# An expert feed-forward stage: first weights in contiguous stationary tiles, second weights in eight rows of 1 KB a partition

## The chip, the cores and the metric
The kernel runs on one core of one Trainium2 chip. The metric is the device time of one execution in microseconds (us). Engines: TensorE (PE; its weight loads are shown as PEld), VectorE (DVE), ScalarE (ACT), GpSimd (POOL) and SyncE (SP), which only issues transfers.

## What is computed
The input x is (4, 512, 256), 2048 tokens of 256 values in float32. Four blocks follow each other, each added to x: attention against a context, a mixture of experts, attention in a band, and a choice of adapters. The change is in the second:

```
logits = xf @ Wg                                   # 2048 x 8
top_vals, top_idx = jax.lax.top_k(logits, 2)
comb = einsum(one_hot(top_idx), softmax(top_vals)) * alpha
for e in range(8):
    hdn = layernorm(xf, ln_w[e], ln_b[e])
    a = gelu(hdn @ fc1_w[e] + fc1_b[e])            # 256 -> 1024
    y = a @ fc2_w[e] + fc2_b[e]                    # 1024 -> 256
    out = out + y * comb[:, e:e + 1]
```

## The kernel before
`program` (L1843) runs `norm_inputs` and `attention` for the first attention, then `norm_inputs`, `gates` and `experts` for the mixture, then the second attention and the adapters. Each of these is a block that ends in a barrier of all engines. On each engine the instructions run in the order in which they are written, and semaphores tie the engines to each other.

`send_tables` (L1827) runs on SyncE in the first `norm_inputs`. It writes a table in DRAM, `small_rows`, with one row of 268 values for each expert and partition (1024 rows): eight values of the first bias, two scales, two offsets and the whole second bias. The first bias is one transfer of 1024 runs of eight words (L1830). Three transfers behind it fill `sent_rows` with tokens (L1840).

`gates` (L1076) finds the two experts of each token and sorts tokens into blocks of 256 of the same expert. There are 23 blocks: block j below 8 belongs to expert j, blocks 8 to 22 take what is over, and their expert is known only at run time. VectorE works out `g.owner`, for each of the 15 surplus blocks the table row 128 x expert + partition, as the last thing it does (L1203), one small operation after another with a wait on each.

`experts` (L1220) first scatters the tokens (GpSimd, L1304, 32 indirect transfers), then works block by block. For block j TensorE turns the token rows (`turn`, L1384), VectorE scales and shifts them (`scale_t`, L1343, with values of the small rows), TensorE makes 8 hidden steps (`hidden`, L1395, each 2 matmuls in float32, which the profile shows as 4 instructions), ScalarE applies gelu (L1324), TensorE makes 8 output steps (`output`, L1408, 4 instructions each), and VectorE adds the second bias (L1352). TensorE's order is hidden step n, output step n - 2, and after the fifth hidden step of a block and the output step beside it the turning of the next block. So the last two output steps of a block stand behind the first hidden steps of the next.

The weights lie in `g.w1` and `g.w2`, two buffers each. The first weights of a partition are two rows of 1024 values, and hidden step s takes the columns s, s + 8, s + 16 and so on (`raw1`, L1246), so the stationary operand steps over eight words. Partition p then holds hidden unit 8p + s, and the second weights of partition p are the eight rows 8p to 8p + 7, 8 KB in one piece. For blocks 0 to 7 SyncE loads them with plain transfers (L166, L169, L172, for block j + 2 once block j is through with the buffer), then the token rows (L1258). For blocks 8 to 22 GpSimd does it with three indirect transfers a block, in this order: first weights when the hidden steps of block j - 2 are done (L1294), second weights when its output steps are done (L1296), small rows (L1299).

At the end GpSimd gathers the results of the tokens (L1313, 32 indirect transfers of 128 rows of 1 KB), and VectorE adds them to x (L1364, L1368).

Of the kernel before, what the change touches and what calls it, by code (L numbers as in the profile page):

```python
# [5 lines left out]
F32 = mybir.dt.float32  # L6
F32R = mybir.dt.float32r
ALU = mybir.AluOpType
# [3 lines left out]
P = 128  # L12
D = 256
KD = D // P
# [12 lines left out]
E = 8  # L27
F = 1024
NF = F // P
# [3 lines left out]
NBLOCK = (2 * TOK + E * (BLOCK - 1)) // BLOCK  # L33
OVER = NBLOCK - E
SMALL = NF + 2 * KD + D
TABLE_DMAS = 3 + E + 3
U32 = mybir.dt.uint32


# [69 lines left out]
class Experts:  # L109
# [3 lines left out]
    def __init__(self, nc, sb, psum, sem, a):  # L113
        self.u = sb("g_u", [P, NT, D], F32)
        self.weight, self.slot = sb("g_weight", [P, 2, NT], F32), sb("g_slot", [P, 2, NT], U32)
        self.owner = sb("g_owner", [P, OVER], U32)
        self.root_u = sb("g_root_u", [P, NT], F32)
        self.wg, self.alpha = sb("g_wg", [P, KD, E], F32), sb("g_alpha", [P, E], F32)

        self.wg_halves = sb("g_wg_halves", [P, KD, 2, E], F32R)  # L120
        self.logit_ps = psum("g_logit_ps", [P, BANK], F32)

        self.w1, self.w2 = sb("g_w1", [P, 2, KD * F], F32), sb("g_w2", [P, 2, NF * D], F32)
        self.small = sb("g_small", [P, 4, SMALL], F32)
        self.w1_dram = a["L0_ffn_fc1_w"].rearrange("e (p k) f -> (e p) (k f)", k=KD)
        self.w2_dram = a["L0_ffn_fc2_w"].rearrange("e (p j) d -> (e p) (j d)", j=NF)
        self.small_dram, self.sent, self.made = a["small"], a["sent"], a["made"]
        self.small_loads = sem("g_small_loads")
        self.w1_loaded, self.w2_loaded = ([sem(f"g_{n}_loaded{i}") for i in range(2)] for n in ("w1", "w2"))
        self.small_loaded = [sem(f"g_small_loaded{i}") for i in range(4)]  # L130

        self.w1_fetched, self.w2_fetched = ([sem(f"g_{n}_fetched{i}") for i in range(2)] for n in ("w1", "w2"))
        self.small_fetched = [sem(f"g_small_fetched{i}") for i in range(4)]
# [19 lines left out]
    def wait_w2(self, eng, j):  # L153
        if j < E:
            eng.wait_ge(self.w2_loaded[j % 2], 16 * (j // 2 + 1))
        else:
            eng.wait_ge(self.w2_fetched[j % 2], 16 * ((j - E) // 2 + 1))

    def wait_small(self, eng, j):
        if j < E:  # L160
# [5 lines left out]
        sp.dma_start(self.w1[:, e % 2, :], self.w1_dram[P * e:P * e + P, :]).then_inc(self.w1_loaded[e % 2], 16)  # L166

    def load_w2(self, sp, e):
        sp.dma_start(self.w2[:, e % 2, :], self.w2_dram[P * e:P * e + P, :]).then_inc(self.w2_loaded[e % 2], 16)  # L169

    def load_small(self, sp, e):
        sp.dma_start(self.small[:, e % 4, :], self.small_dram[P * e:P * e + P, :]).then_inc(self.small_loaded[e % 4], 16)  # L172
# [1 line left out]
    def load(self, sp, a, tables_ready):  # L174
# [3 lines left out]
            .then_inc(self.small_loads, 16)  # L178
        sp.wait_ge(tables_ready, TABLE_DMAS * 16)
        for e in range(2):  # L180
# [895 lines left out]
def gates(nc, m, g):  # L1076

    with ExitStack() as ctx:
        sb = lambda n, s, d: ctx.enter_context(nc.sbuf_tensor(f"gate_{n}", s, d))
# [11 lines left out]
        turn, lane = sb("turn", [P, OVER], F32), sb("lane", [P, 1], F32)  # L1091
# [1 line left out]
            sb("ends", [P, E], F32), sb("starts", [P, E], F32), sb("base", [P, E], F32)  # L1093
        shift, early, offset = sb("shift", [P, NT, E], F32), sb("early", [P, NT, E], F32), sb("offset", [P, NT, E], F32)
        slot_f = sb("slot_f", [P, 2, NT], F32)
        passed, owner, owner_row = sb("passed", [P, OVER, E], F32), sb("owner", [P, OVER], F32), sb("owner_row", [P, OVER], F32)
        rank_ps = ctx.enter_context(nc.psum_tensor("gate_rank", [P, BANK], F32))
        iota_ready, tri_ready, dve_step = sem("iota_ready"), sem("tri_ready"), sem("dve_step")
        gap_ready, ex_ready, taken_ready, ranked = sem("gap_ready"), sem("ex_ready"), sem("taken_ready"), sem("ranked")
# [1 line left out]
        with nc.Block() as block:  # L1101
# [23 lines left out]
            def _(dve):  # L1125
                chain = Chain(dve, dve_step)

                def step(instruction):
                    chain.inc(instruction)
                    chain.wait()  # L1130
# [69 lines left out]
                step(dve.tensor_tensor(passed[:, :, :], ended, at_turn, ALU.is_le))  # L1200
                step(dve.tensor_reduce(owner[:, :], passed[:, :, :], AX.X, ALU.add))
                step(dve.tensor_scalar(owner_row[:, :], owner[:, :], float(E - 1), float(P), ALU.min, ALU.mult))
                step(dve.tensor_scalar(g.owner[:, :], owner_row[:, :], lane[:, 0:1], None, ALU.add))  # L1203

            @block.tensor
            def _(pe):
# [13 lines left out]
def experts(nc, m, g):  # L1220
# [4 lines left out]
    with ExitStack() as ctx:  # L1225
        sb = lambda n, s, d: ctx.enter_context(nc.sbuf_tensor(f"ex_{n}", s, d))
# [16 lines left out]
        gathered = [sem(f"gathered{b}") for b in range(B)]  # L1243
        x_half, x_added = sem("x_half"), sem("x_added")

        raw1 = g.w1[:, :, :].rearrange("p a (k n j) -> p a k j n", k=KD, j=NF)  # L1246
        raw2 = g.w2[:, :, :].rearrange("p a (j d) -> p a j d", d=D)

        back = [t[:, :, :].rearrange("p a (t d) -> p (a t) d", d=D) for t in (g.w1, g.w2)]
# [1 line left out]
        with nc.Block() as block:  # L1251
# [35 lines left out]
            @block.gpsimd  # L1287
            def _(pool):
                def fetch(j):

                    index = bass.IndirectOffsetOnAxis(ap=g.owner[:, j - E:j - E + 1], axis=0)
                    par = j % 2
                    pool.wait_ge(h_done, NF * (j - 1))
                    pool.indirect_dma_start(g.w1[:, par, :], None, g.w1_dram, index).then_inc(g.w1_fetched[par], 16)  # L1294
                    pool.wait_ge(o_done, NF * (j - 1))
                    pool.indirect_dma_start(g.w2[:, par, :], None, g.w2_dram, index).then_inc(g.w2_fetched[par], 16)  # L1296

                    pool.wait_ge(y_ready, j - 3)
                    pool.indirect_dma_start(g.small[:, j % 4, :], None, g.small_dram, index) \  # L1299
                        .then_inc(g.small_fetched[j % 4], 16)  # L1300

                for t in range(NT):
                    for choice in range(2):
                        pool.indirect_dma_start(g.sent, bass.IndirectOffsetOnAxis(ap=g.slot[:, choice, t:t + 1], axis=0),  # L1304
                                                g.u[:, t, :], None).then_inc(scattered, 16)
                for j in range(NBLOCK):
                    if E <= j + 2 < NBLOCK:
                        fetch(j + 2)
                pool.wait_ge(y_stored[0], 16 * ((NBLOCK + 1) // 2))
                pool.wait_ge(y_stored[1], 16 * (NBLOCK // 2))  # L1310
                for t in range(NT):
                    for choice in range(2):
                        pool.indirect_dma_start(back[choice][:, t, :], None, g.made,  # L1313
                                                bass.IndirectOffsetOnAxis(ap=g.slot[:, choice, t:t + 1], axis=0)) \
                            .then_inc(gathered[t // TPB], 16)
# [511 lines left out]
def send_tables(sp, a, done):  # L1827

    small = a["small"]
    sp.dma_start(small[:, 0:NF], a["L0_ffn_fc1_b"].rearrange("e (p j) -> (e p) j", j=NF)).then_inc(done, 16)  # L1830
    sp.dma_start(small[:, NF:NF + KD], a["L0_ffn_ln_w"].rearrange("e (p k) -> (e p) k", k=KD)).then_inc(done, 16)
    sp.dma_start(small[:, NF + KD:NF + 2 * KD], a["L0_ffn_ln_b"].rearrange("e (p k) -> (e p) k", k=KD)).then_inc(done, 16)
    for e in range(E):
        sp.dma_start(small[P * e:P * e + P, NF + 2 * KD:SMALL], a["L0_ffn_fc2_b"][e:e + 1, :].to_broadcast([P, D])) \
            .then_inc(done, 16)

    x = a["x"].rearrange("b s d -> (b s) d")
    for r in range(0, NBLOCK * BLOCK, TOK):
        n = min(TOK, NBLOCK * BLOCK - r)
        sp.dma_start(a["sent"][r:r + n, :], x[0:n, :]).then_inc(done, 16)  # L1840
# [85 lines left out]
```

## Time and profile before
| | |
|---|---|
| median of 3 runs | 1721.43 us (1717.08 to 1723.88) |
| the profiled execution | 1720.04 us |
| its span | 1718.4 us |
| PE busy | 1440.7 us (84%) |
| PEld busy | 1115.1 us (65%) |
| DVE busy | 936.7 us (55%) |
| ACT busy | 818.3 us (48%) |
| POOL busy | 654.5 us (38%) |

The first attention ends near 536 us, the gates run from 565 to 581, the scatter from 582 to 624, the expert blocks from 629 to 986, the gathers to 1036, and the second attention and the adapters take the rest. An engine's busy time says little by itself, as the stages have different limits; a stage is read by what its waits end on. Times in the rows below are from the start of the span.

### The profile page before, as it was taken

Reading aid. Unit: us, or ns where it says so; the run is one execution under the profiler, and the core shown is the slowest. Engines: PE = TensorE matmul, PEld = TensorE weight load, DVE = VectorE, ACT = ScalarE, POOL = GpSimd, SP = SyncE. Lnnn points to the kernel's source line nnn. Section 1 sums busy time; section 2 is a strip of 40 time slices with the busy share of each in tenths; the row PEclk is TensorE's granted clock in tenths of the full one; section 3 lists DMA queues with packets and bytes.
Section 4 is the critical chain, followed back from the end, with each engine's and each line's share of the span. In section 5 each row is a group of like instructions: output and inputs, shape, how many; then the busy total and the mean of one; then the engine's idle time right before and its main releaser. Section 6 shows DMA issues by size and latency. Waiting matters only on the chain. (4 is left out here: it accounts for less than half of the span.)

```text
span 1718.4 us, 27654 instructions
## 1 busy us (share of the span) xinstructions
PE 1440.7 (84%) x8835; PEld 1115.1 (65%) x8835; DVE 936.7 (55%) x1986; ACT 818.3 (48%) x2090; POOL 654.5 (38%) x801
## 2 busy tenths in 40 slices
PE   5899999999996239999999905999999999995786
PEld 4666666666665238899999804666666666664454
DVE  6666666666666200111001136777777777777776
ACT  3666666666663102222222203566656566564753
POOL 1454544554543330011111072444444453443442
PEclk9999999999997569999999956999999999997897
DMA  8100000000002115455555230000000000002000
GB/s 242 51 13 1 12 12 0 12 12 12 0 2 105 43 67 185 156 182 190 190 187 174 103 98 25 1 14 10 3 12 12 0 12 12 0 1 56 1 25 25
DMA packets 66513, 97.11 MB, mean 57 GB/s; under 512 B 28333, under 2 KB 57930, under 8 KB 60458
## 3 DMA queue, kind: packets, MB, share of 16 engines
q1 hardware_dynamic: 56218, 52.20, 10.2%
q0 software_dynamic: 8112, 41.91, 7.1%
q10 hardware_dynamic: 2112, 2.10, 0.3%
q8 instruction: 39, 0.64, 0.2%
q14 instruction: 32, 0.26, 0.1%
HBM read 83.86 MB, written 19.45 MB: 60 GB/s over the span
## 5 line engine op out<-in xcount | busy, mean ns | idle before, releaser
L650 POOL TENSOR_TENSOR att_probs<-att_probs,att_rsum 128x384 f32<-128x384 f32 x320 | 215.4, 698 | 505.9 <-DVE att_rsum L846 505.9
L725 ACT ACTIVATE att_probs<-att_s,att_negmax 128x256 f32<-128x256 f32 (+3 forms) x512 | 264.1, 526 | 27.1 <-DVE att_negmax L841 25.2
L985 PE MATMUL att_ring<-ident,att_probs 128*128 128x128 f32 x1280 | 199.4, 284 | 56.2 <-DVE att_probs L854 33.9
L1324 ACT ACTIVATE ex_a<-ex_h,g_small 128x256 f32<-128x256 f32 x184 | 87.1, 473 | 324.1 <-PE ex_h L1395 324.1
L985 PEld LDWEIGHTS att_ring<-ident,att_probs 128*128 128x128 f32 x1280 | 135.3, 141 | 131.0 <-issue 55.4
L841 DVE TENSOR_REDUCE att_negmax<-att_s 128x2 f32<-128x768 f32 (+3 forms) x256 | 211.1, 824 | 8.8
L1343 DVE TENSOR_SCALAR ex_t<-ex_t,g_small 128x256 f32<-128x256 f32 x46 | 22.9, 539 | 350.7 <-DMA g_small<-small_rows,g_owner 204.0
L1395 PE MATMUL ex_h<-ex_t,g_w 128*128 128x256 f32 x736 | 209.6, 408 | 1.1 <-DVE ex_t L1343 1.1
L1395 PEld LDWEIGHTS ex_h<-ex_t,g_w 128*128 128x128 f32 x736 | 190.6, 331 | 6.5 <-DVE ex_t L1343 1.5
L1408 PE MATMUL ex_y<-g_w,ex_a 128*128 128x256 f32 x736 | 188.7, 379 | 0.0
L1003 PE MATMUL att_z<-att_pT,att_v 128*64 128x256 f32 (+1 forms) x1536 | 166.9, 352 | 1.5 <-DVE att_pT L866 1.5
L866 DVE COPY att_pT<-att_ring 128x384 f32<-128x384 f32 (+2 forms) x192 | 110.8, 577 | 102.5 <-PE att_ring L985 100.1
L660 POOL TENSOR_TENSOR x_sb<-x_sb,att_o_sb 128x512 f32<-128x512 f32 x128 | 162.9, 1294 | 8.7 <-ACT att_o_sb L748 8.4
L741 ACT ACTIVATE att_pT<-att_ring 128x512 f32<-128x512 f32 (+1 forms) x192 | 104.5, 544 | 119.1 <-PE att_ring L985 117.5
L1408 PEld LDWEIGHTS ex_y<-g_w,ex_a 128*128 128x128 f32 x736 | 143.5, 195 | 14.5
L839 DVE TENSOR_TENSOR att_s<-att_s,masks 128x256 f32<-128x256 f32 (+1 forms) x256 | 125.6, 491 | 21.1 <-PE att_s L970 20.9
L1003 PEld LDWEIGHTS att_z<-att_pT,att_v 128*64 128x64 f32 x1536 | 92.5, 136 | 58.2 <-issue 33.2
L934 PE MATMUL att_ring<-cT_hi,att_w_hi 128*128 128x512 f32 x256 | 113.1, 442 | 0.0
L854 DVE TENSOR_SCALAR att_probs<-att_probs,att_rsum 128x256 f32<-128x256 f32 (+1 forms) x192 | 103.4, 580 | 3.4
L725 ACT ACTIVATION_READ_ACCUMULATOR att_probs<-att_s,att_negmax 128x1 f32 x512 | 104.5, 204 | 0.0
L1294 POOL DMA_INDIRECT g_w<-in_L_ffn_fc_w,g_owner x15 | 14.1, 940 | 237.0 <-PE ex_h L1395 237.0
L934 PE MATMUL att_ring<-cT_hi,att_w_lo 128*128 128x512 f32 x256 | 101.4, 396 | 0.0
(277 smaller groups left out, 2800.4 us busy)
## 6 DMA issues: line engine op xcount, KB each, us to landing
g_w<-in_L_ffn_fc_w SPq DMA_DIRECT2D x16, 1024.0 KB, 5.3
ex_rows<-sent_rows SPq DMA_DIRECT2D x23, 256.0 KB, 2.9
made_rows<-ex_y SPq DMA_DIRECT2D x23, 256.0 KB, 2.1
x_sb<-in_x SPq DMA_DIRECT2D x4, 512.0 KB, 8.6
in_c<-in_ctx ACTq DMA_DIRECT2D x4, 512.0 KB, 9.2
out<-x_sb SPq DMA_DIRECT2D x4, 512.0 KB, 2.9
sent_rows<-in_x SPq DMA_DIRECT2D x1, 1792.0 KB, 23.6
g_small<-small_rows SPq DMA_DIRECT2D x8, 134.0 KB, 5.3
```

The costliest lines, as they stand in the source:

```text
L650: pool.tensor_tensor(tile, tile, rsum[:, j, h:h + 1].to_broadcast([P, width[j]]), ALU.mult) \
L660: pool.tensor_tensor(rows, rows, o_sb[:, a, :], ALU.add).then_inc(x_added, 1)
L725: act.activation(probs[:, j, h, 0:width[j]], s_ps[i % 2][:, h, 0:width[j]], ACT.Exp, bias=negmax[:, j, h:h + 1], accum_out=sums[:, j, h:h ...
L741: act.activation(turned_into(pT, q), turned_from(q), ACT.Copy).then_inc(pT_act_ready, 1)
L839: dve.tensor_tensor(tiles, tiles, mask, ALU.add).then_inc(masked, 1)
L841: dve.tensor_reduce(negmax[:, j, :], s_ps[i % 2][:, :, 0:width[j]], AX.X, ALU.max, negate=True).then_inc(max_ready, 1)
L866: dve.tensor_copy(turned_into(pT, q), turned_from(q)).then_inc(pT_dve_ready, 1)
L934: last = pe.matmul(out[:, :], w[:, i, k, :], a[:, k, cols], start=(n == 0), stop=(n == 5))
L985: last = pe.transpose(bank_of("T", q)[:, P * n:P * n + P], probs[:, j, h, P * t:P * t + P], m.ident[:, :])
L1003: last = pe.matmul(z_ps[DH * h:DH * h + DH, 2 * P * g + c0:2 * P * g + c1], v[:, i, t, h, :], pT[:, g, h, t, c0:c1], start=(opens and n < ...
L1395: last = pe.matmul(h_ps[n % 4][:, 0:BLOCK], raw1[:, j % 2, k, s, :], t32[:, j % 2, k, :], start=(k == 0), stop=(k == KD - 1))
L1408: last = pe.matmul(y_ps[j % 2][:, i, :], a_sb[:, n % RING, cols], raw2[:, j % 2, s, :], start=(s == 0 and i == 0), stop=(s == NF - 1), ski ...
```

## The change
Hidden step s now takes the columns 128s to 128s + 127 of the first weights, in one piece. Partition p then holds hidden unit 128s + p, so the second weights of a partition are eight rows of 256 values that lie 128 rows apart. For blocks 0 to 7 that is one transfer with eight runs of 1 KB a partition, for blocks 8 to 22 eight indirect transfers, each with its own list of rows. The lists are made at the end of the gates, in nine more operations, of which the last eight don't wait for each other. The first bias has to lie in the table in the same order, and is written there in eight transfers of 1024 single words.

```
-TABLE_DMAS = 3 + E + 3
+TABLE_DMAS = NF + 2 + E + 3
-        self.w2_dram = a["L0_ffn_fc2_w"].rearrange("e (p j) d -> (e p) (j d)", j=NF)
+        self.w2_dram = a["L0_ffn_fc2_w"].rearrange("e f d -> (e f) d")
@@ wait_w2
-            eng.wait_ge(self.w2_fetched[j % 2], 16 * ((j - E) // 2 + 1))
+            eng.wait_ge(self.w2_fetched[j % 2], 16 * NF * ((j - E) // 2 + 1))
@@ load_w2
-        sp.dma_start(self.w2[:, e % 2, :], self.w2_dram[P * e:P * e + P, :]).then_inc(self.w2_loaded[e % 2], 16)
+        sp.dma_start(self.w2[:, e % 2, :].rearrange("p (j d) -> p j d", d=D),
+                     self.w2_dram[F * e:F * e + F, :].rearrange("(j p) d -> p j d", p=P)).then_inc(self.w2_loaded[e % 2], 16)
@@ gates, VectorE
-                step(dve.tensor_scalar(g.owner[:, :], owner_row[:, :], lane[:, 0:1], None, ALU.add))
+                chain.inc(dve.tensor_scalar(g.owner[:, :], owner_row[:, :], lane[:, 0:1], None, ALU.add))
+                step(dve.tensor_scalar(owner_f[:, :], owner_row[:, :], float(F // P), lane[:, 0:1], ALU.mult, ALU.add))
+                for s in range(NF):
+                    chain.inc(dve.tensor_scalar(g.owner_row[:, s, :], owner_f[:, :], float(P * s), None, ALU.add))
+                chain.wait()
@@ experts
-        raw1 = g.w1[:, :, :].rearrange("p a (k n j) -> p a k j n", k=KD, j=NF)
+        raw1 = g.w1[:, :, :].rearrange("p a (k j n) -> p a k j n", k=KD, j=NF)
@@ experts, GpSimd, fetch
-                    pool.indirect_dma_start(g.w2[:, par, :], None, g.w2_dram, index).then_inc(g.w2_fetched[par], 16)
+                    for s in range(NF):
+                        row = bass.IndirectOffsetOnAxis(ap=g.owner_row[:, s, j - E:j - E + 1], axis=0)
+                        pool.indirect_dma_start(g.w2[:, par, D * s:D * s + D], None, g.w2_dram, row) \
+                            .then_inc(g.w2_fetched[par], 16)
@@ send_tables
-    sp.dma_start(small[:, 0:NF], a["L0_ffn_fc1_b"].rearrange("e (p j) -> (e p) j", j=NF)).then_inc(done, 16)
+    for j in range(NF):
+        sp.dma_start(small[:, j:j + 1].rearrange("(e p) a -> e p a", p=P),
+                     a["L0_ffn_fc1_b"].rearrange("e (j p a) -> j e p a", j=NF, a=1)[j],
+                     allow_slow_non_contiguous=True).then_inc(done, 16)
```

## Rows read from the trace of the kernel before

**Rows 1.** Busy time in a stretch: length, each engine, granted clock, transfers' share, GB/s
```profile
742.40:985.60 243.20, 243.14 (x1095) 228.95 (x1093) 24.59 (x47) 62.30 (x131) 42.43 (x45) 1.00 0.49 170
```

**Rows 2.** Weight loads by tile, least, median and greatest duration in ns
```profile
L1395 PEld LDWEIGHTS ex_h<-ex_t,g_w x736: 312/336/340, 629.3 to 982.3; 128*128 128x128 f32 x184
L1408 PEld LDWEIGHTS ex_y<-g_w,ex_a x736: 190/190/333, 634.2 to 985.0; 128*128 128x128 f32 x184
```

**Rows 3.** Timeline of a surplus block: start, duration, instructions, idle before and releaser
```profile
802.74 0.94 POOL L1294 DMA_INDIRECT g_w<-in_L_ffn_fc_w,g_owner  x1 [8.40 <-PE ex_h L1395]
803.17 1.11 PE L1395 MATMUL ex_h<-ex_t,g_w 128*128 128x256 f32 x4
...
804.12 1.03 PE L1408 MATMUL ex_y<-g_w,ex_a 128*128 128x256 f32 x4
...
804.98 1.11 PE L1395 MATMUL ex_h<-ex_t,g_w 128*128 128x256 f32 x4
...
807.23 0.94 POOL L1296 DMA_INDIRECT g_w<-in_L_ffn_fc_w,g_owner  x1 [3.56 <-PE ex_y L1408]
...
808.47 0.95 POOL L1299 DMA_INDIRECT g_small<-small_rows,g_owner  x1 [0.30 <-issue]
...
813.27 1.00 DVE L1343 TENSOR_SCALAR ex_t<-ex_t,g_small 128x256 f32<-128x256 f32 x2 [12.19 <-DMA g_small<-small_rows,g_owner]
```

**Rows 4.** The fifteen fetches of first weights by tile, durations, first and last start
```profile
L1294 POOL DMA_INDIRECT g_w<-in_L_ffn_fc_w,g_owner x15: 936/936/986, 742.4 to 953.6; - x15
```

**Rows 5.** Timeline of the last block's end
```profile
985.58 0.69 DVE L1352 TENSOR_TENSOR ex_y<-ex_y,g_small 128x512 f32<-128x512 f32 x1 [11.94 <-PE ex_y L1408]
```

**Rows 6.** Timeline of the last gather and of the work that waits for it
```profile
1028.20 0.95 POOL L1313 DMA_INDIRECT g_w<-made_rows,g_slot  x1 [0.30 <-issue]
1030.95 1.67 DVE L1364 SCALAR_TENSOR_TENSOR x_sb<-g_w,g_weight,x_sb 128x256 f32<-128x256 f32 x4 [4.99 <-DMA g_w<-made_rows,g_slot]
```

**Rows 7.** Timeline in one of blocks 0 to 6: the token rows' issue and turning
```profile
698.45 0.43 SPq L1258 DMA_DIRECT2D ex_rows<-sent_rows  x1
...
704.16 0.74 PE L1384 MATMUL ex_t<-ident,ex_rows 128*128 128x128 f32 x4 [1.16 <-DMA ex_rows<-sent_rows]
```

**Rows 8.** Transfers: GB/s in 40 slices of the first 10 us; plain weight loads
```profile
GB/s 0 0 0 0 0 0 0 45 90 37 61 111 311 336 369 389 340 381 393 373 369 381 336 373 348 360 373 381 393 385 389 369 389 389 389 377 389 385 389 373
...
g_w<-in_L_ffn_fc_w SPq DMA_DIRECT2D x16, 1024.0 KB, 5.3
```

**Rows 9.** Timeline of the first stage: SyncE's issues and VectorE's last work
```profile
18.59 0.61 SPq L1830 DMA_DIRECT2D small_rows<-in_L_ffn_fc_b  x1
...
19.94 0.86 SPq L1832 DMA_DIRECT2D small_rows<-in_L_ffn_ln_b  x1
...
27.02 3.28 SPq L1840 DMA_DIRECT2D sent_rows<-in_x  x3
...
28.58 0.69 DVE L365 TENSOR_TENSOR uT_lo<-in_ps,uT_hi 128x512 fp32r<-128x512 f32 x1 [0.18 <-ACT uT_hi L334]
```

**Rows 10.** Timeline of the end of the gates and the first scatter
```profile
580.67 0.23 DVE L1203 TENSOR_SCALAR g_owner<-gate_owner_row,gate_lane 128x15 uint32<-128x15 f32 x1
582.60 1.23 POOL L1304 DMA_INDIRECT sent_rows<-g_u,g_slot  x1 [15.95 <-POOLq L64]
```

**Rows 11.** Timeline of TensorE after two short idle times
```profile
519.93 1.06 PE L985 MATMUL att_ring<-ident,att_probs 128*128 128x128 f32 x8 [2.75 <-DVE att_probs L854]
...
1615.13 0.80 PE L1768 MATMUL ad_r<-ad_h_hi,ad_dec_hi 64*128 64x512 f32 x2 [2.58 <-DVE ad_diff L1690]
```

**Rows 12.** Busy time and granted clock in stretches after idle times
```profile
519.90:523.00 3.10, 2.92 (x27) 2.35 (x28) 2.11 (x5) 1.95 (x5) 1.61 (x2) 1.00 0.00 0
...
1615.10:1618.00 2.90, 2.73 (x12) 1.79 (x12) 2.81 (x5) 2.17 (x6) 2.66 (x4) 0.50 0.01 3
...
1054.50:1058.00 3.50, 3.48 (x8) 2.80 (x9) 1.22 (x4) 0.52 (x1) 0.00 (x0) 0.50 0.19 58
1058.00:1062.00 4.00, 3.22 (x16) 2.19 (x15) 1.38 (x2) 1.28 (x3) 0.00 (x0) 0.97 0.31 80
```

More of the change, by code:

```diff
@@ L115, in __init__ @@
         self.weight, self.slot = sb("g_weight", [P, 2, NT], F32), sb("g_slot", [P, 2, NT], U32)
-        self.owner = sb("g_owner", [P, OVER], U32)
+        self.owner, self.owner_row = sb("g_owner", [P, OVER], U32), sb("g_owner_row", [P, NF, OVER], U32)
         self.root_u = sb("g_root_u", [P, NT], F32)
@@ L1095, in gates @@
         slot_f = sb("slot_f", [P, 2, NT], F32)
-        passed, owner, owner_row = sb("passed", [P, OVER, E], F32), sb("owner", [P, OVER], F32), sb("owner_row", [P, OVER], F32)
+        passed, owner, owner_row, owner_f = sb("passed", [P, OVER, E], F32), sb("owner", [P, OVER], F32), \
+            sb("owner_row", [P, OVER], F32), sb("owner_f", [P, OVER], F32)
         rank_ps = ctx.enter_context(nc.psum_tensor("gate_rank", [P, BANK], F32))
```

## The prediction, made before the changed kernel was run
> **What bounds the kernel now.** I read the page's busy slices first, then the busy time by stretch, then the expert stage in order of time. The change touches the expert stage (629.3 to 985.6 us), one piece of the gates before it and one of the first stage. From 742.4 to 985.6 TensorE is busy 243.14 of 243.20 us at full clock [rows 1]: there nothing but TensorE sets the time. In those blocks (j = 8 to 22, the surplus blocks, whose weights GpSimd fetches) a block takes 15.09 us: from the first of the fifteen first-weight fetches to the last, (953.6 - 742.4) / 14 [rows 4]. Inside, four matmul instructions of a hidden step take 804.12 - 803.17 = 0.95 us and four of an output step 804.98 - 804.12 = 0.86 [rows 3], though both stream 256 columns. What differs is the stationary operand: its load is recorded at 336 ns where it steps over eight words and at 190 where it is contiguous [rows 2]. In blocks 0 to 6 TensorE waits besides for the token rows, 1.16 us a block [rows 7].
>
> The second thing to see is who else is on time. GpSimd's three issues for a block lie at 802.74 (first weights, when the hidden steps of block j-2 end), 807.23 (second weights, when its output steps end, 4.49 later) and 808.47 (the small rows, 1.24 later); VectorE starts scaling at 813.27, released by the small rows, and ends at 814.27; TensorE needs that only when block j begins, one period after the hidden step at 803.17, at 818.26 [rows 3]. So 4 us of slack lie between the small rows and TensorE, and the small rows stand behind the second weights in GpSimd's order.
>
> **The contiguous stationary tiles.** Each hidden step should fall to the pace of an output step: 0.95 - 0.865 = 0.085 us, 8 x 0.085 = 0.68 a block, 23 x 0.68 = 15.6 in all if TensorE stays the bound. A block would take 15.09 - 0.68 = 14.4. Nearest rows: the output step itself; it can't gain more than that, since the matmul stream then sets the pace, and it may gain nothing if the 0.09 has another cause. Against this gain speaks the Trainium skill, TensorE: Matmul & The Clock Gate, section LDWEIGHTS (loading the stationary operand): a weight load's time goes by its number of columns, some 107 ns for 128. By it the layout wouldn't matter and the gain would be nought; the two load rows of this trace, 336 against 190 at equal columns, disagree [rows 2].
>
> **Eight fetches in place of one.** An indirect transfer of 128 rows of 1 KB is in the trace: the gathers at the end of the stage. Each holds GpSimd for 0.95 us, with 0.30 of issue ahead of it, so one every 1.25, and the last, issued at 1028.20, frees VectorE at 1030.95, 2.75 later [rows 6]. Eight take 8 x 1.25 = 10.0 us on GpSimd where one took 1.24. Queued behind them is the small rows' fetch. Let O be the end of the output steps of block j-2. Small rows issued at O + 10.0, landed at + 2.75, two scalings of 0.5 each: VectorE is done at O + 13.75. Before, that was 814.27 - 807.23 = 7.04. The 2.75 is from the gathers; the other bound is the small rows' own 813.27 - 808.47 = 4.80 [rows 3], but there 1 MB of second weights issued just ahead was still on the rings. Now each 128 KB piece has 1.25 us to itself, so I take the gather.
>
> Unstalled, O comes 4.49 - 0.17 = 4.32 after the hidden steps of block j-2 end, and block j starts 14.4 + 0.4 after that point. VectorE is done at 4.3 + 13.75 = 18.05. So TensorE stalls 18.05 - 14.8 = 3.3 us before block 8. TensorE runs in order: the last two output steps of block j-1 stand behind the first hidden steps of block j, so the stall moves the next O too, and the chain closes on itself. From scaled tokens to the next O: 0.06 to start, two hidden and two output steps (4 x 0.865) and the drain (807.23 - 803.17 = 4.06 before, less 0.17) = 3.95. Period 3.95 + 13.75 = 17.7 in place of 15.09. From 742.4: 18.1 to block 8's start, 14 x 17.7 = 247.8 to block 22's, which then runs free: before, from its start (953.6 + 15.09 + 0.43 = 969.1) to 985.58 it was 16.5 [rows 3 to 5], now 15.8. Sum 281.7 against 243.2: **+38.5**. The last piece of second weights lands at about O + 8.75 + 2.75 = O + 11.5, before the small rows, and isn't needed until after them.
>
> **What the stall does to TensorE's clock.** A TensorE idle for 2.75 us kept the full 2.4 GHz (clock 1.00 after 519.9), one idle for 2.58 came back at 1.2 GHz (0.50 after 1615.1) [rows 11, 12]. A stall of 3.3 can go either way. After a long idle the clock was 0.50 until 1058.0 and 0.97 in the mean of the next 4 us [rows 12]: back 3.6 us after work began at 1054.5. Half speed for about 4.6 us (my estimate, somewhat above that row, as the stage's own first matmuls are longer at it) puts 2.3 us on the path between scaled tokens and O; the bounds are nought and the whole 3.5 of matmuls in that stretch. I take 9 of 15 stalls as losing the clock: 9 x 2.3 = **+20.7**. Beside this stands the Trainium skill, TensorE: Matmul & The Clock Gate, section HAM oscillation: where each burst waits for its DMA the clock falls at every wait. By it all 15 would lose it, the rival below; the trace has one short idle on either side.
>
> **Blocks 0 to 6.** The second weights still come in one transfer, now of 1 KB runs. Loads in 1 KB rows ran at 370 to 390 GB/s in the first 10 us; 1 MB at that rate is 2.8 us, and 1 MB in 8 KB rows had a median of 5.3 from issue to landing, so the run length isn't what limits it and I cost it at nothing [rows 8]. Were it slower, each us would go straight into the stall for the token rows, which are queued behind it on SyncE (issued 698.45, TensorE starts on them at 704.16) [rows 7]; twice the 2.8 would be 7 x 2.8 = 20 us, the other bound. There only 0.17 (an earlier O) and the three hidden steps after the turn (0.26) are gained: 7 x 0.43 = **-3.0**.
>
> **Gates.** After the owner's row nine small operations are added, one of them waited for, each about 0.2 with a wait and 0.06 to 0.2 without: +0.7 to +1.9, taken **+1.2**. VectorE is the last before the barrier (580.67), and GpSimd's scatter starts behind it at 582.60 [rows 10], so nothing hides them.
>
> **The tables.** One transfer of 1024 runs (0.61 us of issue) becomes eight of 1024 single words on SyncE's queue; the neighbours cost 0.61 to 0.86 each [rows 9]. SyncE's last issue ends at 30.30, VectorE's last work at 29.27 [rows 9]: SyncE holds the barrier, so it counts in full. 8 x 0.8 - 0.6 = **+6**, between 4.5 and, if single words back the rings up and the three token copies behind them wait, 12. The tables themselves are wanted only at 538 us.
>
> **Sum.** Against the profiled execution (1720.04 us, its span 1718.4; the median of the runs is 1721.43, 0.1% above): 1720.0 + 6.0 + 1.2 - 3.0 + 38.5 + 20.7 = 1783.4. Forecast **1783**.
>
> **Rivals.**
> (a) The clock holds through the stalls: 1783.4 - 20.7 = 1763. For it: the kept idle at 519.9 [rows 11, 12].
> (b) The clock falls in all 15: 15 x 2.3 = 34.5, 1797; at the full 3.5 each, 1815.
> (c) The small rows need 4.8 us: 15 x 2.05 = 31 more, stalls of 5.3 and the clock always lost: 1797 + 31 = 1828. For it: their own row [rows 3]; against: what stood ahead of them then.
> (d) The other side: GpSimd issues a gather faster than 1.25 us. The loop stays under a TensorE-bound block when 3.95 + 8c + 3.75 is at most 14.4, that is c at most 0.84. Then 1720.0 - 15.6 + 1.8 (what the token rows keep of blocks 0 to 6) + 1.2 + 6.0 = 1713, and with the cheapest tables 1712: faster. Against: c is 1.25 in the gathers and 1.24 between the two issues in the stage itself [rows 3, 6], the busy part alone 0.95.
> (e) The layout isn't what makes hidden steps slow: O comes 0.17 later in each period, no block gains: about 3 + 3 more, stalls shorter by 0.5: 1789 or, with fewer clock losses, 1780.
>
> **How the numbers follow.** Forecast with a mixed clock 42%, (a) 20%, (b) 18%, (c) 8%, (d) 5%, (e) 7%. The range takes in (a) with the small tables and gates and some us more, (b) to near its far end, and (e): 1757 to 1813. It leaves out (c), (d) and second weights that land late in blocks 0 to 6 as well as a mostly lost clock. Faster by over 0.5% (under 1712.8) needs (d) at its better end: 0.03; within 0.5% (about what a measurement of this kernel can tell from no change) 0.03; slower 0.94.
>
> **What would show it.** In the profile after: weight loads of the hidden steps at 190 ns in place of 336; four hidden matmul starts in 0.86; eight second-weight issues 1.25 apart, then the small rows; VectorE waiting for the small rows and TensorE for VectorE's scaling, 15 times 3.3 us; blocks of 17.7 us, or about 20 where the clock fell; SyncE's last issue in the first stage at about 36. The prediction fails if the gathers issue faster, if the small rows land late, or if the clock answers to stalls otherwise than the two rows tell.

## Result and profile after

The changed kernel takes 1805.28 us in the median (1799.9 to 1809.21) against 1721.46 for the kernel before: a ratio of 1.0486, 95% interval 1.0462 to 1.0511. It is slower, by 84 us, of which the profiled executions show 1802.7 - 1718.4 = 84.3 in their spans. Line numbers are up to ten higher than before.

The weight loads and the surplus fetches of the changed kernel by tile, with least, median and greatest ns (they answer to [rows 2, 4]):

```profile
L1404 PEld LDWEIGHTS ex_h<-ex_t,g_w x736: 186/190/338, 647.1 to 1067.3; 128*128 128x128 f32 x184
...
L1417 PEld LDWEIGHTS ex_y<-g_w,ex_a x736: 190/190/338, 651.7 to 1069.9; 128*128 128x128 f32 x184
...
L1304 POOL DMA_INDIRECT g_w<-in_L_ffn_fc_w,g_owner_row x120: 940/946/966, 768.3 to 1047.8; - x120
...
L1300 POOL DMA_INDIRECT g_w<-in_L_ffn_fc_w,g_owner x15: 939/943/990, 764.0 to 1032.4; - x15
```

The contiguous tiles do what they were said to do: the hidden steps' loads fall from 336 to 190 ns [rows 2]. Cut at the first hidden matmul (629.3 before, 647.1 now), the first surplus fetch (742.4, 764.0) and the last block's end (985.58, 1070.5), the 84 us divide so: 17.8 us before the expert blocks, 3.9 in blocks 0 to 6, 306.5 - 243.2 = 63.3 in the surplus part, and -0.6 behind it.

The surplus part, one turn of the loop (from one block's first hidden matmul to the next block's) in the timeline of the changed kernel (it answers to [rows 3]):

```profile
802.80 1.13 PE L1404 MATMUL ex_h<-ex_t,g_w 128*128 128x256 f32 x4 [3.23 <-DVE ex_t L1352]
806.79 0.94 POOL L1304 DMA_INDIRECT g_w<-in_L_ffn_fc_w,g_owner_row  x1 [5.59 <-PE ex_y L1417]
808.03 0.95 POOL L1304 DMA_INDIRECT g_w<-in_L_ffn_fc_w,g_owner_row  x1 [0.30 <-issue]
...
815.53 0.95 POOL L1304 DMA_INDIRECT g_w<-in_L_ffn_fc_w,g_owner_row  x1 [0.30 <-issue]
816.78 0.95 POOL L1308 DMA_INDIRECT g_small<-small_rows,g_owner  x1 [0.30 <-issue]
818.04 0.94 POOL L1300 DMA_INDIRECT g_w<-in_L_ffn_fc_w,g_owner  x1 [0.30 <-issue]
819.66 0.99 DVE L1352 TENSOR_SCALAR ex_t<-ex_t,g_small 128x256 f32<-128x256 f32 x2 [16.33 <-issue]
...
820.71 1.13 PE L1404 MATMUL ex_h<-ex_t,g_w 128*128 128x256 f32 x4 [3.36 <-DVE ex_t L1352]
```

From the block's start to the end of the earlier block's output steps it takes 3.99 us, the eight issues take 9.99, from the small rows' issue to VectorE it is 2.88, and from the scaling to TensorE 1.05: 17.91 us together. The small rows land 2.88 after their issue, no longer 4.80. VectorE's wait is marked "issue", as the profile found no semaphore event for it; it starts 2.74 to 2.93 us behind the small rows' issue in every turn. TensorE stands idle for 3.4 us in the mean before each of the fifteen blocks, and the waits of the stretch from 780 to 1085 us say the same (total, times, longest):

```profile
PE ex_h L1404 <- DVE ex_t L1352: 50.8, 15, 4.0
```

Not all turns take 17.9 us. The fourteen distances between block starts are five of 17.90 to 17.98, four of 19.54 to 19.56 and five of 20.2 to 20.7. The timeline and the granted clock show why:

```profile
840.26 2.07 PE L1404 MATMUL ex_h<-ex_t,g_w 128*128 128x256 f32 x4 [3.31 <-DVE ex_t L1352]
847.03 0.94 POOL L1304 DMA_INDIRECT g_w<-in_L_ffn_fc_w,g_owner_row  x1 [8.44 <-PE ex_y L1417]
```
```profile
764.00:1070.50 306.50, 255.65 (x1095) 216.99 (x1093) 24.58 (x46) 62.34 (x131) 141.82 (x150) 0.92 0.42 135
...
840.20:845.60 5.40, 5.34 (x13) 4.21 (x14) 0.60 (x2) 0.47 (x1) 0.00 (x0) 0.50 0.69 267
...
875.50:878.90 3.40, 0.02 (x1) 0.00 (x0) 1.00 (x3) 0.00 (x0) 1.35 (x2) 1.00 0.51 122
878.90:879.90 1.00, 0.95 (x4) 0.87 (x5) 0.59 (x1) 0.00 (x0) 0.00 (x0) 1.00 0.98 418
879.90:883.20 3.30, 3.30 (x10) 2.53 (x9) 0.00 (x0) 0.47 (x1) 0.00 (x0) 0.52 0.79 295
```

The block that begins at 840.26 starts at 1.2 GHz (granted clock 0.50 from 840.2 to 845.6 us, four instructions in 2.07 us in place of 1.13), the output steps end 6.77 us later in place of 3.99, and the turn takes 20.7. The one at 878.95 still has the full clock through its idle time and for 1 us of work, then falls to 0.52 for 3.3 us, and its turn takes 19.55. Nine of the fourteen turns lost the clock, and so did the last block: 1070.51 - 1052.98 = 17.5 us where the prediction worked out 15.8 with the clock held. In one of the nine, the turn of 20.22 us, some 0.6 us are not the clock's: the same turn is longer by as much in the two runs below in which it kept the clock (16.01 us against 15.4, and 17.25 against 16.6).

The first stage, the gates and one of blocks 0 to 6 in the timeline (they answer to [rows 9, 10, 7]):

```profile
18.59 16.33 SPq L1840 DMA_DIRECT2D small_rows<-in_L_ffn_fc_b  x8
34.96 2.79 SPq L1843 DMA_DIRECT2D small_rows<-in_L_ffn_ln_w  x1
...
44.72 2.57 SPq L1852 DMA_DIRECT2D sent_rows<-in_x  x3
48.54 0.15 DVE L804 TENSOR_SCALAR att_bqk<-att_b_stage 128x1 f32<-128x1 f32 x1 [19.34 <-PEq L64]
...
597.35 0.23 DVE L1205 TENSOR_SCALAR g_owner<-gate_owner_row,gate_lane 128x15 uint32<-128x15 f32 x1
597.49 0.23 DVE L1206 TENSOR_SCALAR gate_owner_f<-gate_owner_row,gate_lane 128x15 f32<-128x15 f32 x1
597.75 0.70 DVE L1208 TENSOR_SCALAR g_owner_row<-gate_owner_f 128x15 uint32<-128x15 f32 x8
600.16 1.23 POOL L1313 DMA_INDIRECT sent_rows<-g_u,g_slot  x1 [16.83 <-POOLq L64]
...
716.52 0.37 SPq L169 DMA_DIRECT2D g_w<-in_L_ffn_fc_w  x1
...
717.57 0.43 SPq L1264 DMA_DIRECT2D ex_rows<-sent_rows  x1
...
723.72 0.75 PE L1393 MATMUL ex_t<-ident,ex_rows 128*128 128x128 f32 x4 [2.05 <-DMA ex_rows<-sent_rows]
```

The eight transfers of single words take SyncE 16.33 us of issue, 2.04 each in the mean, and the next one 2.79. They are not alike (least, median and greatest in ns):

```profile
L1840 SPq DMA_DIRECT2D small_rows<-in_L_ffn_fc_b x8: 862/1776/3370, 18.6 to 33.4; - x8
```

The first is the one of 0.86 us; the seven behind it take 1.3 to 3.4 us each. SyncE's last issue ends at 47.29 in place of 30.30, all other engines having been ready at 29.2, and the attention starts with it. The gates' nine operations cost (600.16 - 597.35) - (582.60 - 580.67) = 0.9 us. In the block shown, TensorE starts on the token rows 6.15 us after their issue (5.71 before). Its six waits for them in blocks 0 to 6 add up to 12.1 us in place of 5.3. Two of these blocks take 18.5 us where the three between them take 16.4 to 16.6, and behind the wait of 2.45 us in the first of them the granted clock is 0.50 (from 689.0 to 690.0 us).

### The profile page after: what moved, and what is told of

The parts are those of the page before. It is cut to its first block and busy times, and to the rows that moved or that the text cites. A ratio compares the mean times of both kernels' runs of the same rounds, so it can differ in the third digit from the quotient of the medians.

```text
span 1802.7 us, 27775 instructions
## 1 busy us (share of the span) xinstructions
PE 1448.7 (80%) x8835; PEld 1093.0 (61%) x8835; DVE 937.4 (52%) x1995; ACT 818.4 (45%) x2090; POOL 754.0 (42%) x906
## 5 line engine op out<-in xcount | busy, mean ns | idle before, releaser
L1417 PE MATMUL ex_y<-g_w,ex_a 128*128 128x256 f32 x736 | 198.9, 395 | 0.0
L1404 PEld LDWEIGHTS ex_h<-ex_t,g_w 128*128 128x128 f32 x736 | 147.4, 205 | 79.4 <-DVE ex_t L1352 58.3
L1304 POOL DMA_INDIRECT g_w<-in_L_ffn_fc_w,g_owner_row x120 | 113.4, 945 | 135.3 <-PE ex_y L1417 103.4
L1417 PEld LDWEIGHTS ex_y<-g_w,ex_a 128*128 128x128 f32 x736 | 147.7, 201 | 22.8
```

The source lines that it names most:

```text
L1304: pool.indirect_dma_start(g.w2[:, par, D * s:D * s + D], None, g.w2_dram, row) \
L1404: last = pe.matmul(h_ps[n % 4][:, 0:BLOCK], raw1[:, j % 2, k, s, :], t32[:, j % 2, k, :], start=(k == 0), stop=(k == KD - 1))
L1417: last = pe.matmul(y_ps[j % 2][:, i, :], a_sb[:, n % RING, cols], raw2[:, j % 2, s, :], start=(s == 0 and i == 0), stop=(s == NF - 1), ski ...
```

## Experiments

The theory: four separate costs, eight issues ahead of the small rows (with the clock that the stall loses), single words on SyncE, 1 KB runs ahead of the token rows, and a small one in the gates; and one gain, in the hidden steps.

**The contiguous tile alone.** In the kernel before:

```
-        raw1 = g.w1[:, :, :].rearrange("p a (k n j) -> p a k j n", k=KD, j=NF)
+        raw1 = g.w1[:, :, :].rearrange("p a (k j n) -> p a k j n", k=KD, j=NF)
```

> The kernel before, with one edit: hidden step s reads columns 128s to 128s + 127 of the first weights, as in the changed kernel. Second weights, biases and fetches stay as they were, so each hidden unit meets another unit's bias and second weights: the order of the hidden units is no longer the reference's. If the stride of the stationary operand is what makes a hidden step 0.09 us longer than an output step, its weight loads fall from 336 to 190 ns, four hidden instructions take 0.865 us, a surplus block takes 14.4 us and the time falls by about 14 us, to 1707. If something else makes it long (the bank written, the moving operand), the loads fall and the block stays at 15.09: 1721.

Measured 1704.22 us, ratio 0.9907 (0.9889 to 0.9924). Loads and surplus fetches by tile:

```profile
L1395 PEld LDWEIGHTS ex_h<-ex_t,g_w x736: 189/190/339, 629.4 to 965.4; 128*128 128x128 f32 x184
...
L1294 POOL DMA_INDIRECT g_w<-in_L_ffn_fc_w,g_owner x15: 932/936/987, 738.2 to 938.1; - x15
```

A surplus block takes (938.1 - 738.2) / 14 = 14.28 us where it took 15.09. The gain is 0.81 a block: eight hidden steps of 0.087, and about 0.1 more, since the hidden step behind the turning had cost 1.05 us (in the kernel before from 812.70 to 813.75) and now costs 0.87. The stride was the cause, and the rule of the Trainium skill's LDWEIGHTS section (TensorE: Matmul & The Clock Gate), by which only the number of columns counts, doesn't hold here. What the Trainium skill says in Advanced Engine Details and Errata, section Memory Cachelines, fits: the SBUF is read by lines of 16 bytes, and an access pattern that meets a new line with every element is slower. Eight words are 32 bytes.

**One fetch in place of eight.** In the changed kernel, surplus blocks only:

```
-                    for s in range(NF):
-                        row = bass.IndirectOffsetOnAxis(ap=g.owner_row[:, s, j - E:j - E + 1], axis=0)
-                        pool.indirect_dma_start(g.w2[:, par, D * s:D * s + D], None, g.w2_dram, row) \
-                            .then_inc(g.w2_fetched[par], 16)
+                    pool.indirect_dma_start(g.w2[:, par, :], None, g.w2_whole, index).then_inc(g.w2_fetched[par], 16)
```

> The changed kernel, with the second weights of surplus blocks fetched in one indirect transfer of 8 KB a partition as before (the tables, the lists of rows and the plain loads stay changed). In blocks 8 to 22 the second weights are then in the old order while the first ones are in the new, so these blocks' result is not the reference's. If the eight issues ahead of the small rows make the stall, all of it goes and with it the clock losses: surplus blocks at 14.4 us, the stage from the first surplus fetch to the last block's end 243.2 - 10 = 233 us in place of 306.5, total about 1731. If the stall came from something else in the change (small rows of single words, plain loads), it stays near 1804.

Measured 1733.58 us. The surplus fetches of first weights by tile:

```profile
L1301 POOL DMA_INDIRECT g_w<-in_L_ffn_fc_w,g_owner x15: 932/936/990, 768.2 to 968.1; - x15
```

That is 14.28 us a block, and TensorE never waits there. The 1 KB pieces with what they bring are the whole of the surplus part's loss.

**Small rows first.** All eight issues stay, only their place changes:

```
+                    pool.wait_ge(y_ready, j - 3)
+                    pool.indirect_dma_start(g.small[:, j % 4, :], None, g.small_dram, index) \
+                        .then_inc(g.small_fetched[j % 4], 16)
                     pool.wait_ge(o_done, NF * (j - 1))
                     for s in range(NF):
                         ...
-                    pool.wait_ge(y_ready, j - 3)
-                    pool.indirect_dma_start(g.small[:, j % 4, :], None, g.small_dram, index) \
-                        .then_inc(g.small_fetched[j % 4], 16)
```

> The changed kernel, with the small rows of a surplus block fetched ahead of its second weights instead of behind them; all eight issues stay. If only their place ahead of the small rows costs, the stall goes: GpSimd needs 10 x 1.25 = 12.5 us a block, less than 14.4, the last piece lands about 17 us after the hidden steps of block j-2 end and is wanted at 19. Surplus part 233 us, total about 1731, like the kernel with one fetch. If eight issues are too much by themselves (GpSimd's time or late pieces), TensorE waits on second weights or on GpSimd instead and blocks stay above 15.5 us: 1750 or more.

Measured 1728.57 us, ratio 1.0049 (1.0034 to 1.0063). By tile, and the waits of the stretch from 780 to 985 us:

```profile
L1300 POOL DMA_INDIRECT g_w<-in_L_ffn_fc_w,g_owner x15: 939/943/986, 762.5 to 962.5; - x15
```
```profile
DVE ex_t L1351 <- PE ex_t L1392: 177.6, 14, 12.7
...
POOL g_w L1307 <- PE ex_y L1416: 29.3, 14, 2.1
```

Blocks take 14.28 us, as with one fetch: VectorE waits for the turning again, no longer for the small rows. The eight issues cost nothing by themselves; GpSimd still idles 2.1 us a block ahead of the second weights. It was only that the small rows stood behind them.

**Fewer and more pieces ahead of the small rows.** In the changed kernel the loop over the pieces is cut in two, `range(7)` or `range(6)` ahead of the small rows and the rest behind them; or a ninth gather, into a tile of its own, is put ahead of them:

```
-                    for s in range(NF):
+                    for s in range(7):
                         ...
                     pool.wait_ge(y_ready, j - 3)
                     pool.indirect_dma_start(g.small[:, j % 4, :], None, g.small_dram, index) \
                         .then_inc(g.small_fetched[j % 4], 16)
+                    for s in range(7, NF):
+                        ...
```
```
+                    if j > E:
+                        pool.wait_ge(g.extra_fetched, 16 * (j - E))
+                    pool.indirect_dma_start(g.extra[:, :], None, g.w2_dram, row).then_inc(g.extra_fetched, 16)
```

> The changed kernel, with the small rows of a surplus block fetched after seven of its eight pieces of second weights. The loop gets 1.25 us shorter: blocks with the clock held take 17.9 - 1.25 = 16.65 us, stalls fall from 3.35 to 2.1. 15 x 1.25 = 19 us off, and if the clock is lost as often as before (9 of 14, 20 us), the total is 1786. If the length of the stall decides whether the clock is lost, it is lost less often or never at 2.1 us: 1766 with none lost. If the stall is set by something other than the count of pieces ahead, no change: 1804.

> The changed kernel, with the small rows after six of the eight pieces. Blocks with the clock held take 15.4 us, stalls 0.85 us. If clock losses go with the stall's length there should be none and the surplus part is 2 x 14.4 + 14 x 15.4 = about 247 us, total about 1747. If each stall, however short, can cost the clock, blocks of 17 us appear again: up to 1767.

> The changed kernel with a ninth gather, of the last piece of second weights again, into a tile that nobody reads, ahead of the small rows. The loop gets 1.25 us longer: stalls of 4.6 us, blocks of 19.15 us with the clock held, 15 x 1.25 = 19 us more. If the share of blocks that lose the clock grows with the stall (none of 14 at 0.85, four at 2.1, nine at 3.35), nearly all lose it here, 3 to 5 more at 2.2 us: 1830. If the share were a matter of chance alone, nine again: 1823.

Measured 1768.73, 1749.38 and 1829.86 us. First instructions of a block in the timeline, with six pieces ahead, with seven (two blocks) and with nine:

```profile
858.93 1.13 PE L1408 MATMUL ex_h<-ex_t,g_w 128*128 128x256 f32 x4 [0.82 <-DVE ex_t L1356]
```
```profile
796.66 2.07 PE L1408 MATMUL ex_h<-ex_t,g_w 128*128 128x256 f32 x4 [2.10 <-DVE ex_t L1356]
...
831.62 1.13 PE L1408 MATMUL ex_h<-ex_t,g_w 128*128 128x256 f32 x4 [2.12 <-DVE ex_t L1356]
```
```profile
868.46 2.07 PE L1408 MATMUL ex_h<-ex_t,g_w 128*128 128x256 f32 x4 [4.55 <-DVE ex_t L1356]
```

Busy time and clock of the surplus part in the three, in the same order:

```profile
770.00:1016.00 246.00, 230.43 (x1077) 198.68 (x1075) 25.26 (x47) 61.27 (x128) 140.84 (x149) 1.00 0.53 165
```
```profile
761.00:1036.00 275.00, 243.03 (x1097) 208.40 (x1095) 24.84 (x47) 62.56 (x131) 141.79 (x150) 0.97 0.49 150
```
```profile
765.60:1097.00 331.40, 262.45 (x1095) 222.12 (x1094) 24.59 (x46) 62.34 (x131) 155.96 (x165) 0.90 0.41 131
```

| pieces ahead | stall, us | turn with the clock held | turns that lost it | mean clock |
|---|---|---|---|---|
| 6 | 0.85 | 15.4 | 0 of 14 | 1.00 |
| 7 | 2.1 | 16.6 | 4 of 14 (18.3) | 0.97 |
| 8 | 3.35 | 17.9 | 9 of 14 (19.55, 20.2 to 20.7) | 0.92 |
| 9 | 4.6 | none | 14 of 14 (20.5 to 22.2) | 0.90 |

Each piece ahead adds its 1.25 us to the stall, and the share of turns that lose the clock grows with the stall. Each row is one profiled execution, but the count repeats: the three other kernels here that keep eight pieces ahead (words late, words by partition, plain weights in runs of 8 KB) lost the clock in 8, 9 and 9 of 14 turns. Had it been chance at a fixed rate, nine gathers would have given 1823; they gave 1829.86, with all 14 lost. A longer stall makes the turn longer as well, and these runs don't separate the two.

**The tables.** The first run moves the eight transfers of words behind SyncE's loop in the first attention, the second writes them by partition:

```
+def send_first_bias(sp, a, done):
+    ... (the eight transfers, taken out of send_tables)
 (attention, SyncE, behind the loop over the pairs of heads)
+                if behind is not None:
+                    behind(sp)
```
```
-        sp.dma_start(small[:, j:j + 1].rearrange("(e p) a -> e p a", p=P),
-                     a["L0_ffn_fc1_b"].rearrange("e (j p a) -> j e p a", j=NF, a=1)[j],
+        sp.dma_start(small[:, j:j + 1].rearrange("(e p) a -> p e a", p=P),
+                     a["L0_ffn_fc1_b"].rearrange("e (j p a) -> j p e a", j=NF, a=1)[j],
```

> The changed kernel, with the eight transfers of single words issued by SyncE at the end of its work in the first attention (behind the weights of the last pair of heads) instead of ahead of the first stage's barrier. If SyncE's 16.3 us of issue is what moved the first attention from 31.5 to 48.5 us, the attention starts again near 31, and the total falls by 16 to 17 us, to 1788; the attention itself stays as long, as SyncE has nothing else to do then. If the words disturb other transfers instead, attention or the gates grow by as much as is gained.

> The changed kernel, with the eight transfers of single words written partition by partition (128 groups of 8 words) instead of expert by expert (8 groups of 128 words); the same 1024 words each, to the same places. If the leading dimension of 8 keeps each transfer on 8 of the 16 transfer engines, and the backlog there is what stretches SyncE's issues to 2.04 us each, the issues fall to about 1 us, the first stage gets 8 us shorter and the total is near 1796. If the time is that of the words' descriptors themselves, wherever they go, issues stay at 2 us: 1804.

Measured 1781.82 and 1802.95 us. SyncE and VectorE in the timeline, words late:

```profile
30.40 0.15 DVE L806 TENSOR_SCALAR att_bqk<-att_b_stage 128x1 f32<-128x1 f32 x1 [0.88 <-PEq L64]
...
429.46 15.65 SPq L1842 DMA_DIRECT2D small_rows<-in_L_ffn_fc_b  x8
```

and by partition:

```profile
18.33 11.78 SPq L1840 DMA_DIRECT2D small_rows<-in_L_ffn_fc_b  x8
...
44.37 0.15 DVE L804 TENSOR_SCALAR att_bqk<-att_b_stage 128x1 f32<-128x1 f32 x1 [14.79 <-PEq L64]
```

Moved, the attention begins at 30.40, 18.1 us earlier, and the words' issue lies beside an attention that still runs for more than 50 us. The issues take 15.65 us there too, with nothing else on the queue, so the time is the words' own. The span fell by 22.6 us (1802.7 to 1780.1; the time is 23.5 under the median): 15.7 by the first hidden matmul (631.4 in place of 647.1), the rest in the expert stage, where two turns in place of five were of the long kind, above 20 us. Nothing in the edit asks for that last part, so it is chance. Of the 18.1 us, 2.4 were gone by the first hidden matmul. The first attention up to the gates varies by 3.8 us among the runs here that don't touch it, so this doesn't show that the words disturb it. By partition they still take 1.47 us each. The expectation of 1 us missed. Against the changed kernel's profile the attention starts 4.2 us earlier, of which 2.9 were left at the first hidden matmul and 1.5 at the end. But the seven profiles with the words written by expert ahead of the barrier start it anywhere from 46.3 to 48.5 us, with 15.0 to 16.3 us for the eight issues, so the gain at its start is 1.9 to 4.2 us, and that of the issues 3.2 to 4.6. In the stretch from 18.5 to 36 us the packets rose from 6569 to 10292:

```profile
DMA packets 10292, 0.06 MB, mean 3 GB/s; under 512 B 10291, under 2 KB 10291, under 8 KB 10291
```

So the order of the words held them back in part; what the rest goes by is not shown, as no run changes their count. The edit changes the leading dimension from 8 to 128, and with it the order in which the addresses follow, and the run doesn't separate the two. The Trainium skill, DMA: Bandwidth & Descriptors, section Why a DMA increments its semaphore by 16 and not by 1, says that a transfer runs on the largest number of transfer engines, up to 16, that divides its slowest dimension: 8 for the 8 groups, 16 for the 128. The trace agrees in the direction alone: the issues went 1.4 times as fast and the packets 1.6 times, not twice.

**The plain second weights in runs of 8 KB.** In the changed kernel:

```
-        sp.dma_start(self.w2[:, e % 2, :].rearrange("p (j d) -> p j d", d=D),
-                     self.w2_dram[F * e:F * e + F, :].rearrange("(j p) d -> p j d", p=P)).then_inc(self.w2_loaded[e % 2], 16)
+        sp.dma_start(self.w2[:, e % 2, :],
+                     self.w2_dram[F * e:F * e + F, :].rearrange("(p j) d -> p (j d)", p=P)).then_inc(self.w2_loaded[e % 2], 16)
```

> The changed kernel, with the second weights of blocks 0 to 7 loaded in one run of 8 KB a partition as before. In blocks 0 to 7 the second weights are then in the old order while the first ones are in the new, so these blocks' result is not the reference's. If the 1 KB runs are what made the token rows behind them late (TensorE waits 1.9 to 2.5 us before turning them, 1.2 before the change), the waits go back to 1.3 us, and the six blocks from 647 to 764 get 6 x 0.8 = 5 us shorter: 1799. If it is only that the matmuls got shorter and the wait the longer, the waits stay at 2 us: 1804.

Measured 1795.29 us. The plain weight loads in the list of transfers (KB each, median us to landing), first of the changed kernel, then of this one:

```profile
g_w<-in_L_ffn_fc_w SPq DMA_DIRECT2D x16, 1024.0 KB, 6.2
```
```profile
g_w<-in_L_ffn_fc_w SPq DMA_DIRECT2D x16, 1024.0 KB, 5.2
```

From the first hidden matmul to the first surplus fetch it takes 757.0 - 646.7 = 110.3 us in place of 116.9. TensorE's waits for the token rows are 0.9 to 1.9 us, in the changed kernel 1.4 to 2.5. Their sum falls from 12.1 to 7.9 us. So the run length did cost about 0.7 us of wait a block, and the two blocks of 18.5 us, where a wait had cost the clock too, are gone (none is above 16.5).

**The three repairs together, and the third alone.** The first run puts the small rows first, the words late, and on SyncE the token rows of blocks 2 to 7 ahead of the second weights. The second is this last edit alone in the kernel before:

```
                         g.load_w1(sp, j + 2)
+                        load_rows(j + 2)
                         sp.wait_ge(o_done, NF * (j + 1))
 ...
-                    if j + 2 < NBLOCK:
+                    if E <= j + 2 < NBLOCK:
                         load_rows(j + 2)
```

> The changed kernel with three repairs together: small rows of surplus blocks fetched ahead of the second weights; single words issued at the end of the first attention; token rows of blocks 2 to 7 issued ahead of the second weights on SyncE. If the three costs are separate and what is left is the shorter hidden step, then from 1728.6 (small rows first): 17 to 18 us less for the tables, 6 waits of 2 us and a clock loss or two, 12 to 14 us, less for the token rows: 1698, 1.3% under the kernel before. If the repairs meet (the rows now queue ahead of the weights, and these come late), TensorE waits on weights in blocks 2 to 7 and the total stays above 1705.

> The kernel before with the third repair alone: token rows issued ahead of the second weights. Its six waits of 1.2 us go, 7 us: 1713. The distance to the kernel with all three repairs is then what the contiguous tiles are worth in all 23 blocks, 184 hidden steps of 0.087 us, 16 us, less 1 us for the gates. If token rows are not what TensorE waited for, nothing changes: 1720.

Measured 1693.96 us with all three, ratio to the kernel before 0.9849 (0.9832 to 0.9866), and 1711.81 us with the third alone, ratio 0.9946 (0.9931 to 0.9962). All three, by tile:

```profile
L1303 POOL DMA_INDIRECT g_w<-in_L_ffn_fc_w,g_owner x15: 939/943/987, 731.4 to 931.3; - x15
```

After its first hidden matmul at 631.6 TensorE has no wait above 0.5 us up to the end of the blocks, and a block takes 14.28 us. The two kernels are 17.9 us apart in the medians, 16.1 in the profiled executions; 16 less 1 was expected. In the profiles the expert blocks, from the first hidden matmul to the last bias, take 330.2 us against 349.1. These 18.9 us are what the contiguous tiles are worth there: 184 x 0.087 = 16.0, the 0.1 us behind each of 23 turnings 2.3, and a rest of 0.6. The blocks begin 2.6 us later than with the third edit alone, 0.9 of it for the gates' operations.

## Why the prediction held, and where a term missed

Forecast 1783 in a range of 1757 to 1813, measured 1805.28. The likeliest case came: a stall before every surplus block, closed on itself, with the clock lost in part of them. The total alone would not tell this case from rival (b), which reached from 1797 to 1815; the count of turns does. The sum is 21 us short, and nearly all of that is three terms that came out larger than they were put: tables 10.7, blocks 0 to 6 6.9, surplus part 4.1.

- What bounds the kernel and the small rows as the step that comes late: shown by the waits of the changed kernel, and by the small rows put first, which takes the whole loss of the surplus part away.
- The contiguous tiles: 0.68 us a block was worked out, 0.81 measured. The sum left out the hidden step behind the turning.
- The loop: 17.7 us forecast, 17.91 measured. The gather's 1.25 and landing of 2.75 held (1.25 and 2.88). Over fourteen turns the difference is 3 us. The first stall was put at 3.3 us and was 3.33. That the small rows would land in the gathers' 2.75 and not in their own 4.80 was a choice between two rows, and it was right.
- The clock: 9 of 15 stalls at 2.3 us were taken, 20.7 in all. Ten of 15 lost it: four by 1.6, five by 2.7 in the mean, the last by 1.7, 21.6 in all, of which 0.6 are not the clock's. The split between the two short idle times of [rows 11, 12] was thin ground for nine, and that the count came so near is in part luck; the four runs with stalls of 0.85 to 4.6 us give it the ground that it lacked.
- The tables are the term that was mis-sized: 6 us, at most 12, and it measured 16.7 (the gates' first product moved from 567.10 to 583.78). The step took the issue time of neighbours with as many runs, 0.61 to 0.86, for each of the eight. That held for the first alone (0.86); the ones behind it take 1.3 to 3.4, 2.04 in the mean of the eight, and the next transfer pays too (2.79). The step named the rings that might back up, but bounded it at 12.
- Blocks 0 to 6: -3.0 forecast, +3.9 measured. The step that failed is the cost of nought for 1 KB runs, argued from GB/s of the first loads. [Rows 8] show 336 to 393 there once the loads run, not 370 to 390, and that was the rate of several loads side by side, set against the landing time of one. The landing of the plain second weights rose from 5.3 to 6.2 us, and it goes straight into TensorE's wait, as the step said it would if it came; two of the waits cost the clock besides, which the step did not price. The 1.16 us a block of [rows 7] was one block's, too: the six waits before the change were 5.3 us together.
- Gates: +1.2 forecast, 0.9 measured.

The measured terms add up: 16.7 + 0.9 + 0.2 (scatter to first matmul) + 3.9 + 63.3 - 0.6 behind the stage = 84.4, against 84.3 between the spans.

Of the rivals, the clock that always holds and the clock that always falls both missed the count; the second came true only with nine pieces ahead. The Trainium skill, TensorE: Matmul & The Clock Gate, section HAM oscillation, describes that case, in which every wait costs the clock. Here none, four, nine or all of fourteen waits did, as the stall grew from 0.85 to 4.6 us. Small rows that need 4.8 us, and gathers faster than 1.25 us, are refuted by the timeline. That the layout isn't the cause of the slow hidden steps is refuted by the first experiment.

Left open: why some stalls of equal length keep the clock, and what makes the words' issues slower from the second on and still 1.47 us each when they are written by partition.

## What to carry to other kernels

Where one transfer becomes eight, price not the eight but what stands behind them in the queue: the last small load of the list set the pace here, and moving it to the front took back 77 of 84 us with all eight still there, the hidden steps' gain among them. A stall of TensorE like these, of 2.1 us and more, should be priced with the clock that it may cost, here 1.6 to 2.8 us on top of each turn that lost it. A layout that suits the array is worth having if its rearrangement is paid for where nobody waits: word-sized transfers belong beside long work, not ahead of a barrier.

## What the runs showed that was not expected

Eight transfers of 1024 single words in a row cost the issuing engine 2.04 us each in the mean (16.33 and, alone on the queue, 15.65 us), 1.47 when they are written by partition, though the first of them costs 0.86 as a neighbour does. One transfer of 1024 runs of eight words took 0.61. The clock can also fall after the stall: at 878.95 us TensorE had the full clock for 1 us of work and then 0.52 for 3.3. And a plain load of 1 MB in runs of 1 KB landed about 1 us later than in runs of 8 KB, though the loads of the first 10 us, in 1 KB rows, had run at 336 to 393 GB/s together.
